# Edge network computed on edges in given order ahead of their sort, its rows gathered into sorted order during attention

### Which function is being tuned?

```python
def graph_attention(h, src, dst, Wq, Wk, Wv, Wo, ...):       # first layer
    q, k, v = (h @ Wq), (h @ Wk), (h @ Wv)                   # 1250 nodes, 8 heads of 64
    e = einsum('ehd,ehd->eh', k[src], q[dst]) / sqrt(64)
    attn = softmax of e over the edges of one dst
    a = segment_sum(attn[:, :, None] * v[src], dst)
    ...
def experts(x, gate_w, ...):                                 # first layer, 8 experts, top 2
    probs = softmax(xf @ gate_w.T + gate_b)
    topw, topi = top_k(probs, 2)
    sel_w, sel_idx = top_k(w of routed tokens, cap)          # per expert: needs each token's rank
    ...
def messages(node_feats, edge_attrs, edge_feats, ...):       # second layer
    h = edge_feats                                           # 20000 x 8
    for W in (W_mlp1, W_mlp2, W_mlp3):
        h = SILU_2MOM * silu(h @ W / sqrt(W.shape[0]))       # 20000 x 64: the edge network
    tpw = h @ W_mlp4 / sqrt(64)
    ...
```

### What was edited?

- The edge network moves into the front and works on the records in the given order, as they lie in SBUF ahead of the scatter: 157 columns of 128 edges in 20 batches, of which 8 run before the nodes are turned and 12 after the values. Its third layer has the hidden features as the stationary operand, four products of 128 columns per batch in place of one of 512, so that its output has edges in partitions; it is stored row by edge to hid_edges.
- Each record carries its edge's number in a column that was zero. The number goes through the sort with the record.
- During attention POOL gathers the 64 numbers of each slot's edge from hid_edges, 196 indirect transfers of 128 rows of 256 bytes, about 22 behind the query split of each tile; four of them fill one of two buffers, which SP stores to hid_sorted. The loops of SP and POOL over tiles are unrolled.
- In the placing SP loads a batch of sorted rows, PE turns it (four transposes), ACT copies it, and SP stores it to h3_dram; one batch stands between two comparisons.
- The first expert's weights are loaded in the dense stage and no longer in the placing; the sorted records and the edge network's weights are no longer loaded in the dense stage. The clearing of semaphores moves from behind the first experts to ahead of them. Some scratch of the front is shared or made smaller.

```diff
+        def edge_layers(stack, weights, recs, banks):
+            sb = tile_in(stack)
+            weights_blank, weights_in = sems_in(stack)("mlp_blank", "mlp_weights_in")
+            done = sems_in(stack)("layer_done0", "layer_done1")
+            out = sems_in(stack)("layer_out0", "layer_out1")
+            stored = sems_in(stack)(*[f"hidden_stored{b}" for b in range(4)])
+            W1b, W2b, W3b = weights
+            fT, h1, h2 = sb("fTe", [128, 2, 128]), sb("h1e", [128, 2, 512]), sb("h2e", [128, 2, 512])
+            h3 = sb("h3e", [128, 4, 512])
+            scales = (1 / math.sqrt(8), SILU_2MOM / math.sqrt(EHID), SILU_2MOM / math.sqrt(EHID))
+            by_lane = hid_edges.rearrange("(p c) w -> p (c w)", p=LANES)
+            def clear(pool):
+                nc.gpsimd.memset(W1b[:], 0.0)
+                nc.gpsimd.memset(W2b[:], 0.0)
+                nc.gpsimd.memset(W3b[:], 0.0).then_inc(weights_blank, 1)
+            def load(sp):
+                sp.wait_ge(weights_blank, 1)
+                for tile in range(8):
+                    half = tile % 2
+                    sp.dma_start(W1b[REC * tile + 8:REC * (tile + 1), tile // 2, EHID * half:EHID * (half + 1)],
+                                 I["L1_gnn_W_mlp1"]).then_inc(weights_in, 16)
+                for half in range(2):
+                    mine = slice(EHID * half, EHID * (half + 1))
+                    sp.dma_start(W2b[mine, mine], I["L1_gnn_W_mlp2"]).then_inc(weights_in, 16)
+                    sp.dma_start(W3b[mine, mine], I["L1_gnn_W_mlp3"]).then_inc(weights_in, 16)
+            def where(step):
+                r, rest = divmod(step, 8)
+                stage, x = divmod(rest, 2)
+                batch = 2 * r + x
+                return r, stage, x, batch, min(8, ECOLS - 8 * batch)
+            def on_pe(pe, step):
+                r, stage, x, batch, tiles = where(step)
+                if batch >= EBATCHES:
+                    return
+                pairs = -(-tiles // 2)
+                if step == 0:
+                    pe.wait_ge(weights_in, 16 * 12)
+                if 4 * r + stage > 0:
+                    pe.wait_ge(out[x], 4 * r + stage)
+                if stage == 0:
+                    last = nc.tensor.transpose(banks[x][0:REC * tiles, 0:128],
+                                               recs[:, 8 * batch:8 * batch + tiles, :].rearrange("p t w -> p (t w)"), ident[:])
+                elif stage == 1:
+                    for j in range(pairs):
+                        last = nc.tensor.matmul(banks[x][:, 128 * j:128 * (j + 1)], W1b[0:REC * tiles, j, :],
+                                                fT[0:REC * tiles, x, :], start=True, stop=True)
+                elif stage == 2:
+                    last = nc.tensor.matmul(banks[x][:, 0:128 * pairs], W2b[:], h1[:, x, 0:128 * pairs], start=True, stop=True)
+                else:
+                    for j in range(pairs):
+                        last = nc.tensor.matmul(banks[x][:, 128 * j:128 * (j + 1)], h2[:, x, 128 * j:128 * (j + 1)], W3b[:],
+                                                start=True, stop=True)
+                last.then_inc(done[x], 1)
+            def on_act(act, step):
+                r, stage, x, batch, tiles = where(step)
+                if batch >= EBATCHES:
+                    return
+                cols = 128 * -(-tiles // 2)
+                act.wait_ge(done[x], 4 * r + stage + 1)
+                if stage == 0:
+                    nc.scalar.activation(fT[0:REC * tiles, x, :], banks[x][0:REC * tiles, 0:128], ACT.Copy).then_inc(out[x], 1)
+                else:
+                    if stage == 3 and batch >= 4:
+                        act.wait_ge(stored[batch % 4], 16 * (batch // 4))
+                    dst = (h1[:, x, 0:cols], h2[:, x, 0:cols], h3[:, batch % 4, 0:cols])[stage - 1]
+                    nc.scalar.activation(dst, banks[x][:, 0:cols], ACT.Silu, scale=scales[stage - 1]).then_inc(out[x], 1)
+            def store(sp, batch):
+                used = EHID * min(8, ECOLS - 8 * batch)
+                sp.wait_ge(out[batch % 2], 4 * (batch // 2) + 4)
+                sp.dma_start(by_lane[:, 512 * batch:512 * batch + used], h3[:, batch % 4, 0:used]).then_inc(stored[batch % 4], 16)
+            def all_stored(sp):
+                for b in range(4):
+                    sp.wait_ge(stored[b], 16 * len(range(b, EBATCHES, 4)))
+            def banks_free(pe):
+                for x in range(2):
+                    pe.wait_ge(out[x], 4 * len(range(x, EARLY_BATCHES, 2)))
+            return load, clear, on_pe, on_act, store, all_stored, banks_free
...
+                        load_layers(sp)
...
+                        for b in range(EARLY_BATCHES):
+                            store_hidden(sp, b)
                         for j in range(KC):
                             sp.wait_ge(moved, (j + 1) * len(CHUNKS))
                             for half in range(2):
                                 sp.dma_start(q_dram[:, 2 * j + half, :], QT[DK * half:DK * (half + 1), j % 2, :]).then_inc(q_stored[j % 2], 16)
+                        for b in range(EARLY_BATCHES, EBATCHES):
+                            store_hidden(sp, b)
+                        hidden_stored(sp)
...
+                        clear_layers(pool)
+                        nc.gpsimd.iota(recs[:, :, 2], pattern=[[1, ECOLS]], base=0, channel_multiplier=ECOLS,
+                                       allow_small_or_imprecise_dtypes=True).then_inc(named, 1)
...
+                        pe.wait_ge(recs_ready, 5)
+                        pe.wait_ge(named, 1)
+                        for step in range(EARLY):
+                            layer_pe(pe, step)
...
+                            if n == 4:
+                                layer_banks_free(pe)
...
+                        pe.wait_ge(v_moved, TILES)
+                        for step in range(EARLY, LAYERS):
+                            layer_pe(pe, step)
...
+                        for step in range(EARLY):
+                            layer_act(act, step)
...
+                        for step in range(EARLY, LAYERS):
+                            layer_act(act, step)
...
+                        name_edges(pool, RECS)
...
+                def fetched(i):
+                    return ETILES * i // (TILES - 1)
...
-                        with sp.Fori(1, TILES // 2) as r:
-                            for par in range(2):
-                                stage(sp, 2 * r + par)
+                        for i in range(1, TILES):
+                            if i + 1 < TILES:
+                                stage(sp, i + 1)
+                            for b in range(ETILES // 4):
+                                if fetched(i - 1) < 4 * (b + 1) <= fetched(i):
+                                    store_sorted(sp, b)
+                        sorted_stored(sp)
 
                     @block.gpsimd
                     def _(pool):
-                        split(pool, 1, 1)
-                        with pool.Fori(1, TILES // 2) as r:
-                            for par in range(2):
-                                split(pool, 2 * r + par, par)
+                        for i in range(1, TILES):
+                            split(pool, i, i % 2)
+                            fetch_hidden(pool, range(fetched(i - 1), fetched(i)))
...
-                        pool_work(pool)
...
+        def sorted_edges(stack):
+            edge = tile_in(stack)("edge", [128, ETILES], I32)
+            (named,) = sems_in(stack)("edges_named")
+            def name(pool, RECS):
+                nc.gpsimd.tensor_copy(edge[:], RECS[:, :, 2]).then_inc(named, 1)
+            return edge, named, name
+        def sorted_hidden(stack, edge, named):
+            got = tile_in(stack)("hid_got", [128, 2, 4 * EHID])
+            arrived, stored = sems_in(stack)("hidden_arrived0", "hidden_arrived1"), sems_in(stack)("sorted_stored0", "sorted_stored1")
+            def fetch(pool, tiles):
+                for n in tiles:
+                    b, k = divmod(n, 4)
+                    if n == 0:
+                        pool.wait_ge(named, 1)
+                    if k == 0 and b >= 2:
+                        pool.wait_ge(stored[b % 2], 16 * (b // 2))
+                    pool.indirect_dma_start(
+                        out=got[:, b % 2, EHID * k:EHID * (k + 1)], out_offset=None, in_=hid_edges,
+                        in_offset=bass.IndirectOffsetOnAxis(ap=edge[:, n:n + 1], axis=0)).then_inc(arrived[b % 2], 16)
+            def store(sp, b):
+                sp.wait_ge(arrived[b % 2], 16 * 4 * (b // 2 + 1))
+                sp.dma_start(hid_sorted[b // 2, :, 4 * EHID * (b % 2):4 * EHID * (b % 2 + 1)], got[:, b % 2, :]).then_inc(stored[b % 2], 16)
+            def all_stored(sp):
+                for b in range(2):
+                    sp.wait_ge(stored[b], 16 * len(range(b, ETILES // 4, 2)))
+            return fetch, store, all_stored
...
```

(118 more changed lines are left out.)

37 lines of the change are left out of this document (19 added, 18 removed).

### What does the profiler show before the change?

The page is one execution under the profiler, slowest core; times in us unless marked ns, Lnnn a source line. Parts: engine busy times, 40 slices in busy tenths (PEclk is TensorE's granted clock), DMA queues, the critical chain, the costliest instruction groups (busy, mean ns, idle before and its releaser), DMA issues. The chain is left out here.

```text
span 1960.7 us, 33358 instructions
## 1 busy us (share of the span) xinstructions
PE 1668.1 (85%) x10199; PEld 1199.8 (61%) x10200; DVE 975.7 (50%) x1983; ACT 726.4 (37%) x1707; POOL 559.6 (29%) x655
## 2 busy tenths in 40 slices
PE   0991077899999787898999999579999999898994
PEld 0540033788888555556999999555555555655662
DVE  9220199676676386360000000458888888532233
ACT  1220043555555233443112221155555555432331
POOL 4777500110110021150000000335555555133133
PEclk9996599899999898898999999769999999999997
DMA  6200280100100500657655660465555555618985
GB/s 175 59 7 6 75 333 0 32 19 15 21 11 1 136 21 1 227 142 240 241 218 195 238 217 14 116 165 165 154 155 150 166 155 149 205 50 280 342 281 175
DMA packets 134769, 262.35 MB, mean 134 GB/s; under 512 B 35904, under 2 KB 53668, under 8 KB 130204
## 3 DMA queue, kind: packets, MB, share of 16 engines
q1 hardware_dynamic: 93564, 175.62, 27.4%
q0 software_dynamic: 41120, 85.63, 15.4%
HBM read 203.73 MB, written 57.38 MB: 133 GB/s over the span
## 5 line engine op out<-in xcount | busy, mean ns | idle before, releaser
L1916 PE MATMUL acc<-prod,ohy 128*64 128x256 f32 x1176 | 277.1, 386 | 5.9 <-DVE prod L2029 5.8
L1961 ACT ACTIVATE ohy<-oh,RECS 128x64 f32<-128x64 f32 x784 | 208.1, 336 | 167.5 <-PE acc L1916 167.5
L1916 PEld LDWEIGHTS acc<-prod,ohy 128*64 128x64 f32 x1176 | 153.9, 137 | 146.3 <-issue 81.7
L1893 POOL DMA_INDIRECT rows<-up_dram,idx x196 | 185.7, 947 | 172.4 <-DVE prod L2029 145.8
L1919 PE MATMUL acc<-prod,ohy 128*64 128x256 f32 x784 | 200.8, 394 | 0.0
L2029 DVE TENSOR_TENSOR prod<-w_ps,rows 128x768 f32<-128x768 f32 x196 | 185.8, 948 | 0.0
L246 POOL DMA_INDIRECT rec_dram<-recs,pos x157 | 154.4, 983 | 69.9 <-issue 48.9
L1692 DVE TENSOR_SCALAR FT<-y_ps,b2T 128x188 f32<-128x188 f32 x32 | 13.2, 414 | 322.3 <-PE y_ps L1641 322.3
L620 PE MATMUL ps<-ohS,ohD 128*128 128x512 f16 (+1 forms) x392 | 73.8, 322 | 116.3 <-DVE ohS L601 115.8
L1629 PE MATMUL hid_ps<-FT,W 128*128 128x188 f32 x1024 | 168.2, 326 | 0.7 <-ACT FT L1666 0.7
L1629 PEld LDWEIGHTS hid_ps<-FT,W 128*128 128x128 f32 x1024 | 165.8, 193 | 0.9 <-issue 0.9
(11 more groups left out here) (375 smaller groups left out, 2624.7 us busy)
## 6 DMA issues: line engine op xcount, KB each, us to landing
W<-in_L_ffn_w SPq DMA_DIRECT2D x16, 4096.0 KB, 15.9
bankW_sp<-in_L_ffn_W_sp SPq DMA_DIRECT2D x2, 4096.0 KB, 26.0
xin<-zeros SPq DMA_DIRECT2D x31, 256.0 KB
h_dram<-h3e SPq DMA_DIRECT2D x24, 256.0 KB, 4.5
h<-h_dram SPq DMA_DIRECT2D x24, 256.0 KB, 2.7
QF<-q_dram SPq DMA_DIRECT2D x20, 250.0 KB, 4.3
xin_sp<-zeros SPq DMA_DIRECT2D x18, 256.0 KB
xin_fq<-zeros SPq DMA_DIRECT2D x18, 256.0 KB
```

Source lines behind the costliest of these rows:

```text
L1893: pool.indirect_dma_start(out=rows[:, t, :], out_offset=None, in_=up_dram, in_offset=bass.IndirectOffsetOnAxis(ap=idx[:, par, t:t + 1], ax ...
L1916: upper = lambda m: nc.tensor.matmul(acc[0:HALFB, bank, :].rearrange("p (b c) -> p b c", c=MUL)[:, m:4:3 - m, :], ohs[:, 1 + m, :], pr[:, ...
L1961: last = nc.scalar.activation(ohy[:, t % OHY, i, :], oh[:, par, t, :], ACT.Copy, scale=RECS[:, bass.ds(BATCH * g + t, 1), 4 + i])
```

### How long did it take before?

| what | us |
|---|---|
| median of 3 runs | 1963.41 (1962.48 to 1965.72) |
| the profiled execution's own time | 1962.32 |
| its span in the trace | 1960.7 |
| front: last record scattered by POOL, and first instruction of the stage behind | 226.78 + 0.87, 232.97 |
| placing: first instruction of PE, and first of PE in the experts behind | 785.09, 898.39 |
| the first two batches' eight stages on PE | 785.09 to 793.43 |

### What was expected?

The edge network was taken to set the placing's end, POOL's scatter the front's, and PE attention's pace. 1963.4 - 42 (placing) + 2 (front) + 8 (attention) gave about 1932 us, range 1914 to 1956.

### Faster or slower?

The edit saved 0.84% of the run time.

The changed kernel takes 1944.53 us (median of 10 runs, 1942.42 to 1955.35) against 1962.95 us before (10 runs): a ratio of 0.9916, 95% interval 0.9897 to 0.9934, 18.4 us less. The profiled execution took 1947.46 us with a span of 1945.8, against 1962.32 and 1960.7, so the trace accounts for 14.9 us.

The account below looks back on a forecast made before the run.

Parts of the forecast that it names:

- The front, +2 us: Front: ten pairs of batches at about 9.7 us fill PE's idle time until POOL's scatter ends, PE ending near 230; +2 us.
- Attention, +8 us: End of attention: POOL's gathers nearly fit, 278 of 294 us, but two buffers of four gathers probably stall; +8 us.
- The way to slower: Attention: POOL's gathers at 2.1 us beside DVE take 435 us against 294, kernel about 2060 us; chance of slower 0.07.
- The placing, -42 us: Placing: the edge network sets its end; with its layers gone the stage is 42 us shorter.
- To the first comparison: Placing, 785 to 815.6 us: shrinks by 16 to 18 us, with 8 us of layers ahead of 793.4, about 14 behind.
- From the first comparison to the last scatter: Placing: a turn of about 1.2 us between comparisons; POOL's 4.9 us a tile sets the pace, 50 us instead of 70.
- The end: Placing, behind the last row scatter: the drain of 12 us before the experts mostly goes.

### Why was the prediction right in its direction and too high in its gain?

I forecast 1932 us, a gain of 31; it is 1944.5, a gain of 18.4 and within the range. The main cause of the gain is that the edge network's layers left the placing: from its start to the experts that stage went from 113.3 to 93.9 us. The main cause of the shortfall is that the network's rows now pass through DRAM in that same stage, loaded, transposed ("turned") and stored a batch at a time, and loads, stores and row scatters together do not arrive at the pace of the comparisons: between the comparisons the DMA engines were 0.80 busy on average at 230 GB/s, and PE stood still 11.2 us in seven waits for loads. That the total fell within the range is in part luck: the attention term came out near its size for another reason than the one given.

- **The front, +2 us: right (+1.2), though the price of the layers in it was off.** I priced a pair of batches at 9.7 us from the first pair before (8.3 us). That pair ran partly at a granted clock of 0.50 (785 to 790 us). At 1.00 a pair takes 6.6 us (from one pair's first turn to the next's, below), so PE was done with the network at 202.5 us, not near 230, and 26 us ahead of POOL.

```profile
176.30 0.28 PE L195 MATMUL ps<-ident,recs 128*128 128x128 f32 x1
...
182.87 0.28 PE L195 MATMUL ps<-ident,recs 128*128 128x128 f32 x1
```

- **Attention, +8 us: the size nearly right (+6.0 at its end, the front's 1.2 included) by luck, the reason wrong.** I expected two buffers of four gathers to stall all along. A gather came every 1.25 us, POOL waited for a buffer twice before 600 us, 2.1 us in all, and PE's last scores began at 643.3 us, before at 643.0. The stall that cost time came after 600 us: two waits, 4.62 and 5.39 us. Of the 98 groups of slots these edges fill 84, so the last 28 gathers fetch for empty slots, which all name edge 0: 128 lanes read one row of 256 bytes. There the DMA engines were 0.71 busy at 35 GB/s, against 0.26 at 60 GB/s before 600 us, and the dense stage began 6.0 us late. With different numbers in the empty slots and nothing else changed they were 0.17 busy at 41 GB/s, and the dense stage began at 653.84 us, as before the change (653.78).
- **The way to slower, gathers at 2.1 us each beside DVE and 2060 us in all: did not happen.** A gather took 0.94 us (median; the longest 2.16) and 0.30 to the next.
- **The placing, -42 us: the step that failed; it measured -19.4.** Three terms were mis-sized.
  1. *To the first comparison: -16 to -18 forecast, -10.9 measured (30.5 to 19.6 us).* I counted all 8.3 us of layers ahead of the first transposes as path. After the change those transposes still begin 5.7 us behind the start, and wait for DVE. And I left out what the missing layers do to PE's clock: three groups of ten transposes, 1.23 us each before, take 2.25 to 2.29 at a granted clock of 0.50, about 3 us in all; with the later loads left out and PE's clock held at 1.00 by added work, the way from the first transposes to the first comparison took 10.9 us instead of 13.0. With all loads, turns and stores of the network left out this part still took 18.1 us, at the same half clock.
  2. *From the first comparison to the last scatter: -20 forecast, -5.9 measured (70.0 to 64.1 us).* POOL sets the pace, as I foresaw, at 53.3 us, when the loads behind the first four batches are left out, and at 53.8 when the stores are; with both kept it is 64.1, in another run of the same code 60.7. I had priced a turn as 1.2 us of PE and forgot what feeds it: 256 KB in and 256 KB out per turn, besides 500 KB of row scatters per two turns, at 2.5 us a comparison some 310 GB/s by that sum. Nor is it enough to issue the loads sooner: with eight load buffers the waits for loads vanish, ACT then waits 28.1 us for stores, and this part takes 65.7 us. So it takes loads and stores together; either half alone fits. The DMA engines' busy share says how tight it is (a row has the window, its length, the engines' busy time, PE's clock, the DMA engines' share and GB/s; the changed kernel, then without the later loads, without the stores, and with neither):

```profile
810.00:874.00 64.00, 47.90 (x140) 30.41 (x140) 40.30 (x125) 11.73 (x20) 37.06 (x89) 0.50 0.80 230
...
807.00:861.00 54.00, 45.70 (x143) 29.27 (x142) 40.12 (x125) 11.73 (x20) 37.45 (x90) 0.53 0.69 187
...
805.00:860.00 55.00, 47.39 (x144) 30.37 (x143) 40.36 (x125) 11.80 (x21) 37.93 (x90) 0.51 0.59 164
...
809.00:863.00 54.00, 28.14 (x62) 16.42 (x61) 38.70 (x125) 0.00 (x0) 37.64 (x90) 0.50 0.33 86
```

  Length times share is 51.2 us of the engines' time in the changed kernel. In the 53.3 us of POOL's pace that would ask for a share of 0.96, by this estimate; in no row of ten us there did it pass 0.91. What holds it below is not settled: SP issues loads and stores in one order, and from 823.2 to 847.8 us it spent 23.9 of 24.6 us issuing them, so a load also stands behind the store ahead of it. No run had the stores issued by another engine. The Trainium skill's page "DMA: Bandwidth & Descriptors", in its section "Issuing engines are not separate DMA queues", says that transfers from all issuing engines run on the same 16 DMA engines and interleave. The traces agree: POOL's row scatters landed 5.5 us (median) after their issue with SP's transfers left out, and 6.9 us beside them.
  3. *The end: most of 12 us forecast, -2.7 measured (12.9 to 10.2 us).* I took the last layers for the cause of the time between the last row scatter and the experts. With no edge work in the stage it still takes 10.1 us, of which a scatter needs 5.5 us to land. In the kernel before, the layers ran beside that, until 896.2 us, and the experts began at 898.39. The change also put the clearing of semaphores into this end: SP waits 1.4 us there, and behind the first experts, where the clearing was before, the way from the last store's issue to the next stage's first load went from 5.1 to 3.9 us. So somewhat over 1 us of this end is only moved.
- **PE's clock, which the prediction did not mention, is no part of the comparisons' time, and 2 to 3 us of the way to them.** PE is granted 0.50 through nearly the whole placing now, 0.95 on average between the comparisons before. With the later loads left out and work added that nobody reads, the clock rose to 1.00 and the comparisons took 53.4 us instead of 53.3.

How much was there at all: with nothing of the network left in the placing it takes 81.5 us, with PE's clock at 0.50. The most that the change could have gained there in that state is 31.8 us; 19.4 of them arrived, 10.8 went to loads and stores between the comparisons, and the rest is in the first microseconds. The 10.8 come from one trace; in the run with other numbers in the empty slots, whose placing is the same, it was 7.4. Not settled: the medians differ by 18.4 us, the two traces by 14.9; these 3.5 us lie within the spread of single runs (1942.42 to 1955.35 us) and were not traced.

### What carries over to other kernels?

When work moves out of a stage through DRAM, price the stage that remains by its transfers too: bytes in and out, and those that other engines move, over the pace you hope for, against the rate that the DMA engines reach with such a mix (here 230 GB/s). A wait on a late load is a reason to count traffic before adding buffers: here doubling the load buffers only turned a wait for loads into one for stores. Ask too what the moved work did for PE's clock in the stage that it leaves. And price what follows the moved work by leaving the work out: the end of a stage may have a second reason just behind the first. Let slots that nobody uses name different rows, not one: here the stage behind the gathers then began 6 us sooner.

### What did the hardware show that I had not expected?

- A gather whose 128 lanes all name one row of 256 bytes occupies the DMA engines far longer than one of 128 different rows: 0.71 against 0.17 of the time from 600 to 650 us, at 35 and 41 GB/s. Why one row is slow was not tried.
- PE's row for 820 to 830 us shows it busy for 10.00 of 10 us at a granted clock of 0.50, the lower of its two levels (1.2 GHz). Without the later loads, and with three products added ahead of the first turn and one ahead of each, the same window showed 1.00 (2.4 GHz).
- SP's issue of one transfer took 0.32 to 0.50 us between 807 and 823 us, where the DMA engines' share was 0.71, and up to 3.96 us after that, at shares up to 0.91, so that loads behind stores were issued late as well as landing late. Whether the share or SP's own order causes it was not tried.
